# Attention maxima turned by VectorE and moved by small transfers, and the table scatters gathered behind a round, in a fused attention and expert kernel

**Profile.** One profiled execution on the slowest core, in us unless ns is written; L12 is line 12 of the kernel. 1 busy time (PEld: TensorE's weight loads), 2 busy tenths in 40 slices (PEclk: granted clock), 3 DMA queues, 4 the chain that ended last, 5 costly groups with the idle time before them and its releaser, 6 DMA issues.

```text
span 1380.9 us, 26539 instructions
## 1 busy us (share of the span) xinstructions
PE 1267.6 (92%) x8129; PEld 943.5 (68%) x8130; DVE 796.8 (58%) x1845; ACT 641.9 (46%) x1230; POOL 610.1 (44%) x929
## 2 busy tenths in 40 slices
PE   5888999999999999899999878199999999999997
PEld 3545666666656656566666557188888888888886
DVE  3564765666657656567666644255555555555553
ACT  4364564564654645554655632033433333334332
POOL 2333443443463563553544562334445444544442
PEclk9568999999999999999999989599999999999999
DMA  7112313313334434333333459286552225352221
GB/s 282 62 46 77 127 55 123 117 50 132 103 64 114 105 85 93 111 65 114 115 73 108 78 80 132 44 300 202 162 175 44 42 38 174 55 163 35 42 26 11
DMA packets 64973, 138.78 MB, mean 101 GB/s; under 512 B 13283, under 2 KB 35302, under 8 KB 64626
## 3 DMA queue, kind: packets, MB, share of 16 engines
q0 software_dynamic: 31072, 67.47, 20.5%
q1 hardware_dynamic: 33826, 70.32, 17.8%
HBM read 88.20 MB, written 51.54 MB: 101 GB/s over the span
## 4 chain that ended last, share of the span: by engine, by line
PE 62%; DMA 17%; POOL 8%; ACT 5%; issue 4%; DVE 4%; POOLq 0%; SPq 0%; DVEq 0%; ACTq 0%
PE bank L717 56%; DMA w_rest<-in_w_all 11%; DMA wsplit<-w_rest 6%; PE bank L1001 4%; POOL w_rest L1627 3%; ACT probs_t L1177 2%; DVE nmax L1433 2%; POOL id_table L1644 1%; ACT q_sb L1184 1%; POOL w_high L1625 1%; POOL wsplit L1631 1%; PE bank L993 1%; POOL probs_t L1608 1%; DMA id_table<-route_sb,slot_id 1%; ACT ot_sb L1193 0%
## 5 line engine op out<-in xcount | busy, mean ns | idle before, releaser
L1433 DVE TENSOR_REDUCE nmax<-bank 128x1 f32<-128x512 f32 (+3 forms) x512 | 221.0, 483 | 121.1 <-PE bank L717 119.6
L1177 ACT ACTIVATE probs_t<-bank 128x512 f32<-128x512 f32 (+1 forms) x384 | 181.2, 525 | 116.0 <-PE bank L717 115.7
L1215 ACT ACTIVATE g<-z 128x512 f32<-128x512 f32 x142 | 89.8, 632 | 268.6 <-DVE z L1559 268.6
L717 PE MATMUL bank<-wst,g1t_high 128*128 x568 | 182.1, 402 | 0.9 <-DVE g1t_low L1544 0.9
L1697 POOL DMA_INDIRECT out<-y_sb,sid x71 | 114.3, 1610 | 144.1 <-DVE y_sb L1580 58.9
L1608 POOL TENSOR_SCALAR_AFFINE_SELECT probs_t<-probs_t 128x256 f32<-128x256 f32 x256 | 98.0, 411 | 151.5 <-ACT probs_t L1177 151.1
L1559 DVE TENSOR_TENSOR z<-bank,b_sb 128x512 f32<-128x512 f32 x142 | 98.1, 691 | 66.9 <-PE bank L717 56.3
L717 PE MATMUL bank<-q_sb,k_sb 64*128 64x512 f32 (+3 forms) x512 | 92.8, 397 | 24.6 <-ACT probs_t L1177 15.4
L717 PEld LDWEIGHTS bank<-wst,g1t_high 128*128 128x128 f32 x568 | 101.5, 188 | 19.2 <-issue 1.1
L717 PE MATMUL bank<-wst,g2t_high 128*128 x568 | 110.2, 292 | 1.5 <-DVE g2t_low L1544 1.5
L717 PE MATMUL bank<-wst,g1t_low 128*128 x284 | 111.1, 391 | 0.0
(11 more groups left out here) (209 smaller groups left out, 2875.2 us busy)
## 6 DMA issues: line engine op xcount, KB each, us to landing
wst<-wsplit SPq DMA_DIRECT2D x8, 4096.0 KB, 14.2
w_rest<-in_w_all POOLq DMA_DIRECT2D x64, 256.0 KB, 3.0
wsplit<-w_high POOLq DMA_DIRECT2D x64, 256.0 KB
wsplit<-w_rest POOLq DMA_DIRECT2D x64, 256.0 KB
hrows<-h_sb SPq DMA_DIRECT2D x8, 528.0 KB, 9.3
x_in<-in_xT SPq DMA_DIRECT2D x8, 512.0 KB, 5.1
wb_raw<-in_lora_wb SPq DMA_DIRECT2D x8, 512.0 KB, 3.7
x1t<-in_xT SPq DMA_DIRECT2D x8, 512.0 KB, 4.2
```

The costliest lines, as they stand in the source:

```text
L717: return nc.tensor.matmul(*a, **k)
L1177: taken(nc.scalar.activation(probs_t[:, (2 * g + half) % PT_SLOTS, S * u:S * u + width], at(n, rd)[:, 0:width], ACT.Exp), n, rd)
L1215: nc.scalar.activation(g[:, :], z[:, :], ACT.Gelu).then_inc(s_g, 1)
L1433: ins = V.tensor_reduce(nmax[:, g % 2, half, i:i + 1], at(n, rd)[:, cols], AX.X, ALU.max, negate=True)
```

**Timings so far.**

| What | Value |
|---|---|
| Time, median of 3 runs | 1380.23 us (1374.3 to 1380.92) |
| The profiled execution: its time, its span | 1383.24 us, 1380.9 us |
| TensorE products, busy | 1267.6 us, 92% of the span |
| VectorE, ScalarE, GpSimd busy | 796.8, 641.9, 610.1 us |
| TensorE busy in 300 to 450 us | 144.49 of 150 us, granted clock 0.99 |
| TensorE busy in 450 to 600 us | 138.28 of 150 us, granted clock 0.96 |
| Granted clock over the whole run | 0.949 of full speed |

**Computes.**

```python
# x: 8 x 512 x 256; 16 heads of 16; 8 experts, top 2
x = x + attention(cond(x, itok, cond_weight, cond_bias), W_Q, W_K, W_V, W_o)
#   scores = Q K^T / sqrt(16), causal; probs = softmax(scores); out = probs V; out @ W_o
c = cond2(x, itok, ...)                    # 256 -> 1024 -> relu -> 256, with LoRA per batch element
x = x + ffn(c, w1..w3, b1..b3, gate)       # softmax gate, top 2 of 8 experts, 256 -> 512 -> 512 -> 256
```

**Change tried.** The four products and ScalarE's copies go, and with them their use of a score bank. VectorE writes the two parts of the maxima into a 128 x 32 block and transposes it in blocks of 32 x 32; SyncE moves the rows to partitions 24, 56, 88 and 120 of the strips with four transfers a pair, 2 KB each. The queries' own rows and the selecting matrices are laid out anew around row 24. The two norm products behind the tail step take banks 4 and 5. All eight scatters of one batch element now stand behind the last triangles of a round, for element b - 2 where it was b - 3, ahead of the four later weight pieces.

```diff
-M_LAG, ST_LAG, PV_LAG, NORM_LAG, SCALE_LAG = 4, 5, 12, 20, 21
+M_AT = 24
+M_COLS, M_TILE = 4 * TB, 32
+ST_LAG, PV_LAG, NORM_LAG, SCALE_LAG = 5, 12, 20, 21
...
-        if m is not None:
-            take(("m", m), "score")
         if norm is not None:
-            take(("nn", norm), "score")
+            take(("nn", norm), "score" if step < TAIL_STEP else "end")
...
+        def rows_landed(eng, n):
+            eng.wait_ge(s_mrows[n % 2], 16 * TB * (n // 2 + 1))
...
+            def give_rows(rd, *pairs):
+                for g in pairs if rd.b is not None else ():
+                    n = rd.b * PAIRS + g
+                    sp.wait_ge(s_mturned, n + 1)
+                    for a in range(TB):
+                        sp.dma_start(q_sb[M_AT:P:M_TILE, g, :].bitcast(F32)
+                                     .rearrange("h (i a e) -> h i a e", a=TB, e=M_TILE)[:, :, a, :],
+                                     m_turned[a * M_TILE:a * M_TILE + M_COLS, n % 2, :]).then_inc(s_mrows[n % 2], 16)
...
                     load_in(b1_, e_next)
+                give_rows(rd, 0, 1)
...
                     if rd.b is not None:
+                        give_rows(rd, 2)
                         filled(sp, ("hid", KF - 1), rd)
                         sp.wait_ge(s_x1out, 16 * (rd.p + 1) + 1)
                         load_lora_first(e)
+                        give_rows(rd, *range(3, PAIRS))
                         wait_for(rd, full, hs, v_h)
...
                         if u == 0:
-                            drained(pe, ("m", g), rd)
+                            rows_landed(pe, b * PAIRS + g)
...
-                    if m is not None:
-                        n = ("m", m)
-                        vacant(pe, n, rd)
-                        pe.wait_ge(s_msplit, b * PAIRS + m + 1)
-                        for i in range(TB):
-                            ins = mm(at(n, rd)[:, i * P:(i + 1) * P], mm_sb[:, 2 * i:2 * i + P], id_r[:, :],
-                                     start=True, stop=True)
-                        done(ins, n, rd)
...
-                        for half in range(2):
-                            rows = slice(STRIP * half + M_ROW, STRIP * half + M_ROW + 2)
-                            ins = nc.scalar.copy(q_sb[rows, m, :], at(n, rd)[rows, :])
-                        taken(ins, n, rd)
...
-                            V.tensor_copy(m_parts(0), nmax[:, g % 2, :, :]).then_inc(s_mhigh, 1)
-                            dve.wait_ge(s_mhigh, b * PAIRS + g + 1)
-                            V.tensor_tensor(m_parts(1), nmax[:, g % 2, :, :], m_parts(0).bitcast(F32), ALU.subtract
+                            V.tensor_copy(m_part(g, 0), nmax[:, g % 2, :, :]).then_inc(s_mhigh, 1)
+                            dve.wait_ge(s_mhigh, n + 1)
+                            V.tensor_tensor(m_part(g, 1), nmax[:, g % 2, :, :], m_part(g, 0).bitcast(F32), ALU.subtract
                                             ).then_inc(s_msplit, 1)
+                            dve.wait_ge(s_msplit, n + 1)
...
+                            if n > 1:
+                                rows_landed(dve, n - 2)
+                            V.transpose(m_turned[:, g % 2, :], m_parts[:, g % 2, :].bitcast(F32)).then_inc(s_mturned, 1)
...
                         split_piece(n)
-                        put(b - 3, g // 2 * PUTS // 4, (g // 2 + 1) * PUTS // 4)
+                put(b - 2)
                 for k in range(W_PIECES - IN_STEPS):
```

More of the change, by code:

```diff
@@ L75 @@
 PT_COLS = 2 * S + 2 * P
-M_ROW = 32
-MM_COLS = P + 2 * TB
-M_LAG, ST_LAG, PV_LAG, NORM_LAG, SCALE_LAG = 4, 5, 12, 20, 21
+M_AT = 24
+M_COLS, M_TILE = 4 * TB, 32
+ST_LAG, PV_LAG, NORM_LAG, SCALE_LAG = 5, 12, 20, 21
 STEPS = NORM_LAG + 2 + 6 * (QUADS - 2)
@@ L92, in work_at @@
 def work_at(step):
-    return (chunk_at(step), chunk_at(step - ST_LAG), every(step - M_LAG, CHUNKS, PAIRS),
+    return (chunk_at(step), chunk_at(step - ST_LAG),
             every(step - PV_LAG, 2 * CHUNKS, QUADS), every(step - NORM_LAG, 4 * CHUNKS, KD),
@@ L164, in psum_plan @@
              "tail": [3, 7, 0, 1, 2], "st": [4, 5],
-             "pv": [PV_BANK], "led": [3, 7, PV_BANK]}
+             "pv": [PV_BANK], "end": [4, 5], "led": [3, 7, PV_BANK]}
     if not attends:
@@ L180, in psum_plan @@
     for step in range(STEPS):
-        score, late, m, quad, norm, scale = work_at(step) if attends else (None,) * 6
+        score, late, quad, norm, scale = work_at(step) if attends else (None,) * 5
         for half in range(2) if score is not None else ():
@@ L185, in psum_plan @@
             take(("st", *late, half), "st")
-        if m is not None:
-            take(("m", m), "score")
         if norm is not None:
-            take(("nn", norm), "score")
+            take(("nn", norm), "score" if step < TAIL_STEP else "end")
         if scale is not None:
-            take(("nr", scale), "score")
+            take(("nr", scale), "score" if step < TAIL_STEP else "end")
         for name, piece in fillers_at(step, attends, feeds, leads):
@@ L275, in build_kernel @@
         marks_sb = sb("marks_sb", [P, 3], F32, part_a)
-        mm_sb = sb("mm_sb", [P, MM_COLS], F32R, part_a)
-        id_r = sb("id_r", [P, P], F32R, part_a)
+        m_parts = sb("m_parts", [P, 2, M_TILE], F32R, part_a)
+        m_turned = sb("m_turned", [P, 2, M_TILE], F32, part_a)
         x1t = sb("x1t", [P, KD, S], F32, part_a)
@@ L441, in build_kernel @@
         s_msplit = sem("s_msplit")
+        s_mturned = sem("s_mturned")
+        s_mzero = sem("s_mzero")
+        s_mrows = [sem(f"s_mrows{i}") for i in range(2)]
         s_pmask = sem("s_pmask")
@@ L538, in build_kernel, with m_part @@
         key_tiles_width = [sum(S - kb * P for kb in chunk) for chunk in KEY_CHUNKS]
-        def m_parts(part):
-            return (mm_sb[:, 0:P].rearrange("p (h c) -> p h c", h=2)[:, :, M_ROW:M_ROW + 2 * TB]
-                    .rearrange("p h (i s) -> p h i s", s=2)[:, :, :, part])
+        def m_part(g, part):
+            return m_parts[:, g % 2, 0:M_COLS].rearrange("p (h s i) -> p h s i", h=2, s=2)[:, :, part, :]
+        def rows_landed(eng, n):
+            eng.wait_ge(s_mrows[n % 2], 16 * TB * (n // 2 + 1))
         before_b = [Round.total(i) for i in range(8)]
@@ L658, in turn @@
                                  h_sb[:, :, :]).then_inc(s_hout, 16)
+                else:
+                    give_rows(rd, *range(2, PAIRS))
             e0 = expert_of(0)
@@ L880, in turn @@
                         continue
-                    score, late, m, quad, norm, scale = work_at(step)
+                    score, late, quad, norm, scale = work_at(step)
                     if score is not None:
@@ L1157, in turn @@
                         act.wait_ge(s_sel_f, 32)
-                        nc.scalar.copy(id_r[:, :], id_f[:, :])
-                        nc.scalar.activation(mm_sb[:, :], sel_f[:, :, :].rearrange("p s c -> p (s c)")[:, 0:MM_COLS],
-                                             ACT.Identity, scale=0.0)
                         nc.scalar.copy(sel_sb[:, :, :], sel_f[:, :, :]).then_inc(s_sel, 1)
@@ L1167, in turn @@
                         continue
-                    _, late, m, quad, _, _ = work_at(step)
+                    _, late, quad, _, _ = work_at(step)
                     if late is not None:
@@ L1178, in turn @@
                                                        at(n, rd)[:, 0:width], ACT.Exp), n, rd)
-                    if m is not None:
-                        n = ("m", m)
-                        filled(act, n, rd)
-                        for half in range(2):
-                            rows = slice(STRIP * half + M_ROW, STRIP * half + M_ROW + 2)
-                            ins = nc.scalar.copy(q_sb[rows, m, :], at(n, rd)[rows, :])
-                        taken(ins, n, rd)
                     for n_fill, piece in rd.fillers(step):
@@ L1392, in turn @@
                         dve.wait_ge(s_sel_f, 32)
+                        V.memset(m_parts[:, :, M_COLS:M_TILE].bitcast(F32), 0.0).then_inc(s_mzero, 1)
                     if p is None and n == ("q", 0):
@@ L1416, in turn @@
                         continue
-                    score, _, m, _, norm, scale = work_at(step)
-                    quad = work_at(step - 1)[3]
+                    score, _, _, norm, scale = work_at(step)
+                    quad = work_at(step - 1)[2]
                     if quad is not None and quad % 2 == 1:
@@ L1437, in turn @@
                             drained(dve, ("s", g, u, 1), rd)
-                            if g > 0:
-                                filled(dve, ("m", g - 1), rd)
-                            V.tensor_copy(m_parts(0), nmax[:, g % 2, :, :]).then_inc(s_mhigh, 1)
-                            dve.wait_ge(s_mhigh, b * PAIRS + g + 1)
-                            V.tensor_tensor(m_parts(1), nmax[:, g % 2, :, :], m_parts(0).bitcast(F32), ALU.subtract
-                                            ).then_inc(s_msplit, 1)
+                            n = b * PAIRS + g
```

(30 more changed lines are left out.)

**Effect.** The kernel now needs 0.88% more time.

The changed kernel took 1389.39 us in the median of 8 runs (1384.43 to 1393.41), the kernel before 1376.56 us beside it (8 runs, 1373.33 to 1381.88): a ratio of 1.0088, 95% interval 1.0062 to 1.0113. It is slower by 0.9%. The two profiled spans, 1384.1 and 1380.9 us, lie only 3.2 us apart, since the profiled run of before was above that kernel's usual time.

The account below looks back on a forecast made before the run. TensorE was taken to bound attention, where the change acts. Terms of -42 - 6 + 22 + 6 = -20 us gave 1360 us, set at 1364 because the landing could be later under load; range 1338 to 1392 us.

Parts of the forecast that it names:

- TensorE loses 42 us of products: Attention on TensorE: the four products per pair that turn the maxima, 256 at 0.166 us, go; worth 42 us.
- ScalarE's 74 us are off the bound, 6 us from them and the free bank: ScalarE loses 128 copies, 74 us, but is not the bound; with one more score bank, TensorE waits 6 us less.
- The maxima's rows land late, 22 us of waiting: Transpose and four transfers per pair: 24 pairs wait 0.6 us, the first round's eight 1 us each; 22 us added.
- The slack of 4.4 us: Time from maxima to the product needing their rows: 8.4 us less 4.06 us of probabilities' product, about 4.4 us.
- The 7.2 us that I feared: Median landing time of the nearest small transfers; in the slower case the maxima's rows land after it, 4.8 us late.
- Six more scatters delay GpSimd by 7.9 us, 6 us in the end: Behind a round's last triangles: 7.9 us delay, partly hidden; 2 us for five rounds, less 4 us, makes 6 us.
- The slack of GpSimd: From 500 to 640 us GpSimd's triangles kept TensorE waiting only 5.0 us, so TensorE was taken as the bound.
- The way to slower: Rows 4.8 us late for 32 pairs, half hidden, and GpSimd's 7.9 us in five rounds: 1399 us; slower 0.24.

**Why the prediction was wrong.**

The prediction said 1364 us (1338 to 1392) and faster by over 0.5%. The kernel became slower, 1389.39 us, by a ratio of 1.0088. The time fell within the range, the direction was wrong.

The main cause: the eight table scatters that now stand together behind a round's last triangles, ahead of the weight pieces, make GpSimd late for the next round's first triangles. (A round is the work on one batch element; the triangles are the parts of the probabilities that GpSimd zeroes; the pieces are 256 KB of expert weights that it loads, splits and stores.) The scatters do so less by GpSimd's own time than by slowing the transfers behind them. TensorE's wait for the triangles rose from 6.1 to 50.2 us, in rounds 3 to 7, and that took back what the maxima's new way gave. The block alone, put into the kernel before, made it 48.5 us slower (1430.33 against 1381.83 us) with 52.4 us of that wait.

Step by step:

- **TensorE loses 42 us of products.** Right. The group held 44.2 us over the run, and TensorE's busy time fell by 45.4 us. The whole new way of the maxima (products, ScalarE's copies and score bank gone) is worth about that in time: two kernels with all 64 scatters moved behind the last round took 1354.53 us with it and 1399.57 without, 45 us apart.
- **ScalarE's 74 us are off the bound, 6 us from them and the free bank.** ScalarE's busy time fell by 74.5 us. TensorE's waits for ScalarE's copies, 5.9 us, went, but 5.2 us for the low part of the hidden layer and 2.6 us for the probabilities came: nearly nothing in sum.
- **The maxima's rows land late, 22 us of waiting.** Wrong by size. In the change they cost 2.6 us of waiting in four waits. The prediction took 5 us from the maxima to the rows. With no scatter in the rounds, TensorE used them as early as 3.5 us after the transpose ended, without a wait. The slack of 4.4 us was what remained of 8.4 us beside a product of 4.06 us, but that product ran at a granted clock of 0.58; at full clock the same 32 products take 2.36 us. The 7.2 us that I feared belonged to scatters, and the 2.5 us beside it to a read of the table. The fear was not baseless, though: with the scatters put back between the pairs, TensorE waited 30.7 us for the rows, all of it in the rounds with scatters.
- **Six more scatters delay GpSimd by 7.9 us, 6 us in the end.** This is the step that failed. The issue was priced well: from the first scatter to the next load 10.0 us pass. But I charged the scatters with nothing except GpSimd's time. What was missing is that scatters slow the transfers beside and behind them. The next 256 KB load took 11.1 to 21.7 us, where it takes 3 us with no scatter near. Where 18 subtractions held GpSimd for 11.3 us instead, and scatters stood between the pairs, it took 3.0 to 3.3 us, and TensorE waited 11.2 us for the triangles, not 50.2. With that load issued ahead of the eight scatters, the scatters' issue hid the load, but the store behind it made GpSimd wait for 6.7 to 12.4 us, and 34.3 us of the wait stayed (1365.48 us).
- **The slack of GpSimd.** I took 5.0 us of waiting in 140 us as room. It stood at the first product on the probabilities of round 5, and says the opposite, that GpSimd was already last there: from round 4's last triangles to round 5's first, before had 56.8 us of scatters and pieces one behind the other. In rounds 3, 4 and 6 of before TensorE did not wait for the triangles.
- **The way to slower** named the right place, GpSimd's delay showing in five rounds, and 8.8 us a round came. But it was priced by GpSimd's issue alone, and its sum is not right as written: half of 4.8 us for 32 pairs is 77 us by itself, five times 7.9 us is another 40, and -48 + 77 + 40 - 10 makes 1439 us, not 1399. The 77 us for the rows came as 2.6.

How do GpSimd's issue and the slower transfers share the 50.2 us? With all scatters behind the last round, the changed kernel's GpSimd had 8.5 to 12.4 us to spare before the first product of each of rounds 3 to 7. So 10.0 us of issue would have been nearly free there, an estimate of 4 us in five rounds, and at the start of round 3 eighteen subtractions of 11.3 us, with no scatter before them, made TensorE wait for 0.2 us. In the same place the block took the same slack and its slow load another 18.7 us: TensorE waited 17.9. The two do not add up separately, since each uses up the slack that would have hidden the other. Where scatters between the pairs had used it up already, the subtractions cost 25.2 us (1398.79 against 1373.57 us without them).

Nor was the old place of the scatters free for the new kernel. With them back between the pairs it took 1373.57 us, only 8.3 less than the kernel before beside it (1381.83), where the change as made took 12.8 more than its own (1376.56): the waits for the rows, 30.7 us, took most of the 45 us.

The Trainium skill, page "DMA: Bandwidth & Descriptors", section "Queues, rings and completion order", says that each DMA engine takes turns between the queues it has work for, a whole packet at a time. The trace agrees in so far as scatters on GpSimd's queue slowed transfers on SyncE's: a 512 KB load took 16.8 us where it took 3.7 before, with the engines busy 84% of the stretch from 300 to 320 us and only 61 GB/s moved. In that stretch SyncE's packets took 386 ns each, against 67 ns where subtractions stood in the scatters' place.

The Trainium skill, page "DMA: Bandwidth & Descriptors", section "Specifications", gives 512 B as the least size for full rate, with a read and a write back below it; each scatter here moves 128 values of 4 B. No run tells whether that write back, the turns or something else is the reason, since none changed the size or the place of what is scattered. That is left open. A small size alone is not enough: the maxima's 2 KB transfers go in pieces of 128 B, from SBUF to SBUF, and a 256 KB load at 321.7 us, with three of them issued while it ran and no scatter in the rounds, took 3.0 us.

**What to carry to other kernels.**

Price a small indirect transfer by what it does to the transfers beside it, not by its issue: look for one regular load with and without scatters just ahead of it, and compare the landing times (here 2.9 against 21.7 us). Before work is moved to another place in the order of an engine that is not the bound, find the wait that this engine ends there and count its slack: its idle time before the work that the bound engine waits for, and how early that work is done. Here it was 8.5 to 12.4 us a round with no scatters in the rounds, and nothing in the round where TensorE already waited. When one change has two halves, sort the rounds by which half they hold: rounds 0 to 2 of the changed trace, free of scatters, were 22 us ahead. That told which half paid, but not that undoing the other would win it all: with the scatters put back, 1335 us was expected and 1373.57 measured, since scatters and the new transfers disturb each other.

**What the runs showed of the hardware that was not expected.**

- Scatters of 128 values of 4 B (about 1.0 us of GpSimd each, one every 1.3 us) stretched the transfers near them, on the same queue and on SyncE's: a 256 KB load from 2.9 to 21.7 us, a 512 KB load from 3.7 to 16.8 us, the wait for a piece's store to 12.4 us, and the 2 KB transfers of the maxima so far that TensorE waited 30.7 us for them, where two scatters stood behind each second pair. Sixty-four of them in a row landed 19.6 us after their issue in the median.
- VectorE's transpose of a 128 x 32 block of fp32 took 0.211 us, and a 2 KB transfer 0.52 us of SyncE's queue. With no scatter in the rounds, TensorE used what a pair's four transfers had moved as early as 3.5 us after the transpose, and waited for them 0.3 us in the whole run.
- While TensorE stood idle for 17.9 us, its granted clock in the stretch from 342 to 360 us was 0.61 of full speed, a mix of the 2.4 and 1.2 GHz levels, and 0.73 in the 12 us after. The round's first 32 products of the probabilities took 4.50 us behind that wait, at a granted clock of 0.50, and 2.36 us where no wait stood before them and the clock was 1.00.
